# Context attention: value and output weights multiplied into one on the chip, weighted sums with tokens on the partitions

## The diff under test

The value and output weights of the context attention are multiplied once, at the start of the stage (the value weights are laid out transposed for that). The value projection uses the product, so the attention's weighted sums give the output directly. Their operands change places: the shares are held as weights and the values are streamed, and the result has tokens on the partitions. The bias row, which now is the value bias times the output weights plus the output bias, is put into the two banks first, and the sums accumulate on it; it is made on the chip, split into three bfloat16 terms. The output product and the two ScalarE copies ahead of it go, and the residual is added out of two banks in two halves. The strided attention keeps its way.

```diff
--- before.py
+++ after.py
@@ -65,6 +65,10 @@
 def again(G):
 
     return not (isinstance(G, int) and G == 0)
+
+
+def tiled(x):
+    return x.rearrange("p (t d) -> p t d", d=D)
 
 
 def is_zero(n):
@@ -849,6 +853,12 @@
             norm = [Norm(core, n + f"norm{j}", st, 1e-5, scalar=True) for j in range(2)]
             kept, tabled, zeros_ready, cleared = sem("kept"), sem("tabled"), sem("zeros_ready"), sem("cleared")
             zeros = sb("zeros", [P, GC])
+            merged, bias_all = sb("merged", [P, D]), sb("bias_all", [P, P])
+            bias_term = [sb(f"bias_term{i}", [P, D], BF16) for i in range(3)]
+            bias_rest, bias_sum = sb("bias_rest", [P, D]), sb("bias_sum", [P, D])
+            bias_spread, weights_merged, merged_ready, bias_split = (sem(n) for n in ("bias_spread", "weights_merged", "merged_ready",
+                                                                                      "bias_split"))
+            bias_placed = sem("bias_placed")
         q_bias = sb("q_bias", [P, 1])
         n_const = 6 if strided else 0
         const_loaded, const_ready = sem("const_loaded"), sem("const_ready")
@@ -973,8 +983,8 @@
                                 if b == 0:
                                     pe.wait_ge(q_ready, g + 1)
                                 at, to = v_row(b), bank(j, V[0])[:, v_col(b) * D:(v_col(b) + 1) * D]
-                            i = pe.matmul(to[at:at + K, :], cT[j][:, b * K:(b + 1) * K], core.weight(pre + "v"), start=True,
-                                          stop=True, skip_group_check=True)
+                            i = pe.matmul(to[at:at + K, :], cT[j][:, b * K:(b + 1) * K], core.weight("c_v") if strided else merged[:, :],
+                                          start=True, stop=True, skip_group_check=True)
                         i.then_inc(projected, 1)
 
                 def scores(G):
@@ -1029,13 +1039,17 @@
                         pe.wait_ge(v_ready, g + 1)
                         if again(G):
                             pe.wait_ge(router.placed, g - 1)
+                        else:
+                            pe.wait_ge(bias_split, 6)
+                        for e in range(2):
+                            core.put_row(pe, bank(j, HEADS[e])[:, 0:TG // 2 * D], pre + "bo")
                         for c in HALVES:
                             t, b = divmod(c, 2)
                             rows = slice(v_row(c), v_row(c) + S)
-                            i = pe.matmul(bank(j, HEADS[t % 2])[:, v_col(c) * S:(v_col(c) + 1) * S],
-                                          v[q][j][rows, v_col(c), :], shareT[j][rows, t // 2, S * b:S * (b + 1)],
-                                          start=True, stop=True, skip_group_check=True)
-                        i.then_inc(weighted, 1)
+                            i = pe.matmul(bank(j, HEADS[t % 2])[S * b:S * (b + 1), t // 2 * D:(t // 2 + 1) * D],
+                                          shareT[j][rows, t // 2, S * b:S * (b + 1)], v[q][j][rows, v_col(c), :],
+                                          start=False, stop=True, skip_group_check=True)
+                        i.then_inc(out_done, 1)
 
                 def output(G):
                     for j in range(2):
@@ -1075,7 +1089,8 @@
                         count_picks(2 * (m - 1) + q)
                     if pair_exists(last[0]):
                         heads(back, last[1])
-                        output(back)
+                        if strided:
+                            output(back)
                     if not strided and pair_exists(m):
                         project(front)
                         scores(front)
@@ -1085,6 +1100,13 @@
                 if strided:
                     pe.wait_ge(const_ready, 4)
                 else:
+                    pe.matmul(bank(0, OUT)[:, 0:D], core.weight("x_v"), core.weight("x_o"), start=True, stop=True,
+                              skip_group_check=True)
+                    pe.wait_ge(bias_spread, 1)
+                    core.put_row(pe, bank(0, OUT)[:, D:2 * D], "x_bo")
+                    pe.matmul(bank(0, OUT)[:, D:2 * D], bias_all[:, :], core.weight("x_o"), start=False, stop=True,
+                              skip_group_check=True).then_inc(weights_merged, 1)
+                    pe.wait_ge(merged_ready, 1)
                     pe.wait_ge(router.made, 1)
                 pair_bodies(pe, body)
                 if not strided:
@@ -1112,14 +1134,7 @@
                 def copy_heads(G, lanes):
                     for j in lanes:
                         act.wait_ge(weighted, 2 * G + j + 1)
-                        if strided:
-                            i = act.activation(oT[j][:, :], bank(j, HEADS[0]), ACT.Identity, bias=core.col(pre + "bv"))
-                        else:
-                            tiles = oT[j][:, :].rearrange("p (t e q) -> p t e q", e=2, q=P)
-                            for e in range(2):
-                                i = act.activation(tiles[:, :, e, :], bank(j, HEADS[e])[:, 0:TG // 2 * P].rearrange(
-                                    "p (t q) -> p t q", q=P), ACT.Identity, bias=core.col(pre + "bv"))
-                        i.then_inc(o_copied, 1)
+                        act.activation(oT[j][:, :], bank(j, HEADS[0]), ACT.Identity, bias=core.col(pre + "bv")).then_inc(o_copied, 1)
 
                 def exponentials(G, q):
                     if not strided:
@@ -1161,7 +1176,8 @@
                         without_gain(2 * (m - 1) + q)
                     if pair_exists(last[0]):
                         copy_shares(back)
-                        copy_heads(back, (0,) if strided else (0, 1))
+                        if strided:
+                            copy_heads(back, (0,))
                     if not strided and pair_exists(m):
                         queries(front)
                     if not strided and pair_exists(last[0]):
@@ -1255,7 +1271,14 @@
                                 dve.wait_ge(norm[j].step, norm[j].steps * G)
                             else:
                                 dve.wait_ge(norm[j].applied, G)
-                        dve.tensor_tensor(res[j][:, :], bank(j, OUT), stream[:, group(g)], ALU.add).then_inc(res_ready, 1)
+                        if strided:
+                            i = dve.tensor_tensor(res[j][:, :], bank(j, OUT), stream[:, group(g)], ALU.add)
+                        else:
+                            by_bank = lambda x: x.rearrange("p (t e d) -> p t e d", e=2, d=D)
+                            for e in range(2):
+                                i = dve.tensor_tensor(by_bank(res[j][:, :])[:, :, e, :], tiled(bank(j, HEADS[e])[:, 0:TG // 2 * D]),
+                                                      by_bank(stream[:, group(g)])[:, :, e, :], ALU.add)
+                        i.then_inc(res_ready, 1)
                     for j in range(2):
                         dve.wait_ge(res_ready, 2 * G + j + 1)
                         norm[j].on_vector_first(dve, G, res[j])
@@ -1286,8 +1309,28 @@
 
                 dve.tensor_scalar(q_bias[:, :], core.col(pre + "bq"), scale, None, ALU.mult).then_inc(const_ready, 1)
                 if not strided:
+                    dve.tensor_copy(bias_all[:, :], core.col("x_bv").to_broadcast([P, P])).then_inc(bias_spread, 1)
                     dve.memset(zeros[:, :], 0.0).then_inc(zeros_ready, 1)
+                    dve.wait_ge(weights_merged, 1)
+                    dve.tensor_copy(merged[:, :], bank(0, OUT)[:, 0:D])
+                    dve.tensor_copy(bias_rest[:, :], bank(0, OUT)[:, D:2 * D]).then_inc(merged_ready, 1)
                     router.prepare(dve)
+                    dve.wait_ge(merged_ready, 1)
+                    for i in range(3):
+                        if i:
+                            dve.wait_ge(bias_split, 2 * i)
+                        dve.tensor_copy(bias_term[i][:, :], bias_rest[:, :]).then_inc(bias_split, 1)
+                        dve.wait_ge(bias_split, 2 * i + 1)
+                        if i < 2:
+                            dve.tensor_tensor(bias_rest[:, :], bias_rest[:, :], bias_term[i][:, :], ALU.subtract).then_inc(bias_split, 1)
+                    row = core.rows[:, ROW_NAMES.index("x_bo"), :]
+                    dve.tensor_scalar(bias_sum[:, :], bias_term[0][:, :], core.ident[:, 0:1], None, ALU.mult).then_inc(bias_placed, 1)
+                    for i in (1, 2):
+                        dve.wait_ge(bias_placed, i)
+                        dve.scalar_tensor_tensor(bias_sum[:, :], bias_term[i][:, :], core.ident[:, i:i + 1], bias_sum[:, :], ALU.mult,
+                                                 ALU.add).then_inc(bias_placed, 1)
+                    dve.wait_ge(bias_placed, 3)
+                    dve.tensor_copy(row, bias_sum[:, :]).then_inc(bias_split, 1)
                 if strided:
                     dve.wait_ge(const_loaded, 16 * n_const)
                     dve.tensor_copy(seq_b[:, :], seq[:, :]).then_inc(const_ready, 1)
```

(1 more changed line is left out.)

## What the kernel has to compute

```python
def _L1_xattn_ref(q, k, v, Wq, bq, Wk, bk, Wv, bv, Wo, bo):
    query = q @ Wq + bq
    key_p = k @ Wk + bk
    value = v @ Wv + bv
    scores = jnp.einsum('bqd,bkd->bqk', query / jnp.sqrt(jnp.float32(D)), key_p)
    attn = jax.nn.softmax(scores, axis=-1)
    out = jnp.einsum('bqk,bkd->bqd', attn, value)
    return out @ Wo + bo
...
x = _layernorm(x + _L1_attn_ref(x, ...), axis=-1)
x = _layernorm(x + _L1_xattn_ref(x, ctx_1024, ctx_1024, ...), axis=-1)
x = _layernorm(x + _L1_ffn_ref(x, ...), axis=-1)
```

## Where the time went without the edit

| what | value |
|---|---|
| time, median of 3 runs (lowest to highest) | 2402.46 us (2401.25 to 2403.99) |
| profiled execution, its own time | 2403.42 us |
| span of its profile | 2401.6 us |
| TensorE busy over the span | 1883.0 us (78%) |
| context stage, about 1898 to 2178 us: one loop pass, 2034 to 2068 us | TensorE busy 28.66 of 34.00 us, VectorE 14.83, ScalarE 18.23, GpSimd 18.07 |
| granted TensorE clock in that pass | 0.85 of full speed |
| granted clock, 2175 to 2225 us, behind the stage | 0.50 to 0.53 |

### Its profile

How to read it: one execution, slowest core, us unless ns; L and a number is a source line. 1 busy time by engine, 2 the same in 40 slices (tenths; PEclk the granted TensorE clock), 3 DMA queues, 4 the chain that set the end, 5 groups by cost and what they waited for, 6 DMA issues and landing times. The chain is left out here.

```text
span 2401.6 us, 45906 instructions
## 1 busy us (share of the span) xinstructions
PE 1883.0 (78%) x15488; PEld 1410.5 (59%) x15488; DVE 1279.8 (53%) x4181; ACT 1022.8 (43%) x1800; POOL 632.0 (26%) x708
## 2 busy tenths in 40 slices
PE   6999996999997897867715999999466488872940
PEld 3767764677775676555514999999234355551620
DVE  4666665466665697455533333333587444441138
ACT  2545553555554343434411222222577355541213
POOL 0000000000000011256652333333222135555632
PEclk9999998999999897877757999999777788885975
DMA  3111111111110210111114666665210242201235
GB/s 129 41 31 35 39 27 28 56 37 43 44 39 22 72 60 20 56 49 42 42 33 151 191 191 191 190 191 163 77 53 18 78 89 88 79 19 29 66 93 155
DMA packets 157281, 183.55 MB, mean 76 GB/s; under 512 B 59897, under 2 KB 90213, under 8 KB 156922
## 3 DMA queue, kind: packets, MB, share of 16 engines
q1 hardware_dynamic: 140028, 157.87, 22.5%
q0 software_dynamic: 14848, 20.19, 2.6%
q10 hardware_dynamic: 2304, 4.20, 0.5%
HBM read 112.70 MB, written 37.98 MB: 63 GB/s over the span
## 5 line engine op out<-in xcount | busy, mean ns | idle before, releaser
L1940 POOL DMA_INDIRECT first_out<-gated_y,gated_xs x144 | 139.8, 971 | 282.0 <-DVE gated_y L2044 257.9
L2033 DVE TENSOR_TENSOR gated_hT<-psum,gated_gate 128x512 f32<-128x512 f32 x144 | 99.7, 692 | 207.4 <-PE psum L1976 207.4
L1571 POOL DMA_INDIRECT first_in<-first_rows,first_index x128 | 129.1, 1009 | 104.6 <-DVE first_index L1557 64.4
L1571 POOL DMA_INDIRECT second_in<-second_ticket,second_index x128 | 125.0, 976 | 101.5 <-DVE second_index L1557 61.3
L1976 PE MATMUL psum<-gated_xT,gated_wg 128*128 128x256 f32 x576 | 149.0, 381 | 1.7 <-DMA gated_wu<-in_e_wu 1.7
L1976 PE MATMUL psum<-gated_xT,gated_wu 128*128 128x256 f32 x576 | 148.7, 381 | 0.0
L1988 PEld LDWEIGHTS psum<-gated_wd,gated_hT 128*128 128x128 f32 x1152 | 139.9, 192 | 4.9 <-DVE gated_hT L2033 1.3
L1988 PE MATMUL psum<-gated_wd,gated_hT 128*128 128x128 f32 x1152 | 140.3, 275 | 0.9 <-DVE gated_hT L2033 0.9
L2018 ACT ACTIVATE gated_gate<-psum 128x512 f32<-128x512 f32 x144 | 86.0, 597 | 124.1 <-PE psum L1976 124.1
L1976 PEld LDWEIGHTS psum<-gated_xT,gated_wu 128*128 128x128 f32 x576 | 110.0, 191 | 15.1
L255 POOL TENSOR_TENSOR rotary_norm_rstd<-rotary_norm_var,half 128x4 f32<-128x4 f32 x16 | 16.2, 1010 | 384.7 <-DVE rotary_norm_var L210 384.7
(11 more groups left out here) (411 smaller groups left out, 4662.5 us busy)
## 6 DMA issues: line engine op xcount, KB each, us to landing
gated_wg<-in_e_wg SPq DMA_DIRECT2D x72, 256.0 KB, 3.1
gated_wu<-in_e_wu SPq DMA_DIRECT2D x72, 256.0 KB, 3.6
gated_wd<-in_e_wd SPq DMA_DIRECT2D x72, 256.0 KB, 2.9
gated_xs<-first_in SPq DMA_DIRECT2D x72, 130.0 KB, 2.4
recurrence_picks_rows<-first_out SPq DMA_DIRECT2D x16, 512.0 KB, 3.8
returned<-context_zeros SPq DMA_DIRECT2D x16, 512.0 KB
last_rows<-returned SPq DMA_DIRECT2D x16, 512.0 KB, 4.4
strided_cT<-in_ctx_last SPq DMA_DIRECT2D x16, 320.0 KB, 3.3
```

Of the source, the lines that this page charges most:

```text
L1571: pool.indirect_dma_start(array, bass.IndirectOffsetOnAxis(ap=self.index[q][j][:, k, t:t + 1].bitcast(U32), axis=0), what, None, **bounds) ...
L1940: pool.indirect_dma_start(returned, bass.IndirectOffsetOnAxis(ap=xs[u][:, t, D:D + 1].bitcast(U32), axis=0), y[u % 2][:, t, :], None, boun ...
L2033: dve.tensor_tensor(hT[u % 2][:, 2 * m:2 * m + 2, :].rearrange("p k q -> p (k q)"), up_bank(m), gate[m][:, :], ALU.mult).then_inc(h_ready, 1)
```

## Timing with the edit

New time over old: 0.9866, so faster.

The changed kernel takes 2370.15 us (median of 4 runs, 2368.78 to 2370.97), beside 2403.22 us for the kernel before: a ratio of 0.9866, 95% interval 0.9854 to 0.9878. It is 33 us faster, where 16 us were forecast, and lies outside the range. Its profiled execution took 2369.71 us, with a span of 2367.5 us, against 2403.42 us and 2401.6 us before.

A forecast was written before the change was run, and what follows sets the result against it. The prediction took TensorE to bound the context stage. Its savings, 1.5 + 6 x 1.7 + 2.5 = 14 us and up to 2 more from earlier normalisation, led to 2386 us, range 2376 to 2395.

The forecast's parts named there:

- The low stretch lasts as long as before, so that the projections behind it run slowly instead.: Context loop, TensorE's lower clock: stretch length unchanged, projections behind it slow; loop gains about 1.3 to 2 us per pass.
- The new sums take 2.0 to 2.6 us per pass at the full clock.: Weighted sums on TensorE: 32 instructions, 2.0 to 2.6 us; with 0.4 us for bias rows, 2.4 to 3.0 us.
- What the removed work saves: First sum to query product: 1.2 to 1.8 us less at full clock, 1.7 to 3 us at the lower.
- The last pass: Last context pass, at the lower clock throughout: gives 2 to 3 us, which go through to GpSimd's last sends.
- The wait for the placed picks: TensorE's wait for the chosen places ahead of the sums, 17.3 us in all: stays.
- merging the weights: Start of the context stage: paid under the loads there, about zero.
- VectorE's two half additions: Residual addition on VectorE in two halves: costs some 0.15 us per group.
- GpSimd has over 5 us of slack per pass.: Context loop: GpSimd has over 5 us of slack per pass, while TensorE bounds the stage.
- The rival: New sums do not overlap, 107 ns per instruction (213 low), start adds a few microseconds: 2408 us; slower given 0.03.

## Looking back

### Why the prediction was wrong: the clock gave more than the work that was removed

**The main cause.** In the kernel before, TensorE's clock fell to its lower level once in every pass of the context loop, in the idle gaps ahead of the weighted sums, and with the change less time was spent there. Before, 10.3 us of a 34.24 us pass were low (granted clock 0.85 over the pass); after, 3.5 or 6.7 us of 29.2 to 30.5 us (0.94 or 0.89) in the five passes from the second to the sixth of the loop. The first passes, 33.91 us before and 31.51 us after, had about 10 us low in both. Filling the idle gaps with useless products (float32 products of constants that nothing reads) keeps the clock up. With two gaps filled, the loop passes of the kernel before ran at a granted clock of 1.00 and the kernel went from 2402.25 to 2379.55 us. The changed kernel needed a third gap filled for that, ahead of the router's hidden layer, and went only from 2370.15 to 2366.91 us. So the lower clock cost 22.7 us before and, by the medians, 3.2 us after (there the intervals overlap, 0.9866 and 0.9855 of the time before, each within 0.002): a difference of about 19.5 us. Between the two filled kernels the change is worth 12.6 us. (By the ratios, each to the kernel before of its own series, the three are about 24, 3 and 11 us.) Seven loop passes of the traces say the same: 237.54 us before, 212.16 us filled; 208.72 us after, 204.35 us filled. Of the 28.8 us that they won, 7.8 us are there with the gaps filled and 21.0 us go with the clock.

**"The low stretch lasts as long as before, so that the projections behind it run slowly instead."** This is the step that failed, and the larger one. It put the six loop passes at 1.7 us each; they became 24.5 us shorter, 4.1 us each. In some passes the projections do run low (first query product 2.07 us), but in others the first one already runs at the full clock (1.13 us), although the same wait of 2.6 us lies ahead of the sums; before, it ran partly low in every loop pass (1.24 to 1.46 us). The first query products of two passes of the changed kernel that follow each other, and the first bias row ahead of the second:

```profile
1972.58 2.07 PE L968 MATMUL psum<-context_xT,w 128*128 128x512 f32 x2
...
1999.92 0.59 PE L121 MATMUL psum<-rows,ones_b 128*128 128x256 bf16 x2 [2.59 <-DVE second_index L1600]
...
2003.10 1.13 PE L968 MATMUL psum<-context_xT,w 128*128 128x512 f32 x2
```

The stretch is not a fixed tax that any work behind the gap pays. Nor does it shrink with each piece of work: with the product's work put back behind the new sums the kernel took 2397.05 us, with the old sums but no product 2389.79 us. The one part alone gave 5.2 us and the other 12.5 us, both together 32 us. The Trainium skill, TensorE: Matmul & The Clock Gate, section "Why this matters for your kernels", advises to leave no long idle gaps between bursts of matmuls; the trace agrees, as with the gaps filled the clock stayed up. The gaps here, 1.27 and 2.58 us, are shorter than the one that section warns of, and the clock fell all the same; here the measurement counts. What sets the length of a stretch once it has begun is not settled by these runs.

**The new sums take 2.0 to 2.6 us per pass at the full clock.** Too high: a lane takes 0.60 us, 1.2 us per pass, and sums and bias rows 1.84 us, against 2.4 to 3.0 us forecast. I took the value product, which has the same 128 streamed columns but all 128 rows of the array, as a bound, and added for an order that puts sums with the same output partitions together. The rows show neither for products that use a quarter of the array: 16 instructions of 128 columns are 2048 columns in 0.60 us, 0.29 ns each, where the full-array query product needs 0.43 us for an instruction of 512 columns, 0.84 ns each. With the sums of a quarter put next to each other, two and two, it was still 0.62 us, and the kernel 2372.99 us. The Trainium skill, TensorEngine Tiling (Array Packing), section "Tiling Modes", has a 64x64 mode of four independent tiles. The 2.9 times between 0.84 and 0.29 ns would fit overlap of that kind, but the runs do not show whether the quarters overlap or a product of a quarter is short by itself.

**What the removed work saves.** The kind was right: output product and copies left the path. The first pass, which ran this part at the full clock before and after, became 2.5 us shorter, with 4.27 us down to 1.84 us in this part; 1.2 to 1.8 us was forecast, and the difference is the new sums' size. At the lower clock it is 7.86 us down to 3.18 us (the forecast had misread the first as 7.65 us), 4.7 us where at most 3 was forecast. The last pass was to give 2 to 3 us; the seventh loop interval, from the seventh hidden layer of the router to the eighth, became 4.3 us shorter. The wait for the placed picks stayed as said, and merging the weights cost nothing visible: TensorE's first transposition still waits for the router's loads, and VectorE has made the bias row before its first keys. VectorE's two half additions take 0.76 us per group where the whole one took 0.69 us, 0.07 us more and not 0.15 us.

**"GpSimd has over 5 us of slack per pass."** True before, but only at the lower clock, and the change uses up the rest. GpSimd sends four transfers, 1.28 us each, between the placing of the picks and the normalisation's factor. Before, the factor then waited 4.97 us for VectorE's variance; with the gaps of the kernel before filled, 1.30 to 1.45 us; in the changed kernel at most 0.37 us, and with all its gaps filled not at all, at 29.14 us per pass. This fits the 2.4 us of removed work shortening a full-clock pass only from 30.61 to 29.14 us, 1.47 us, about the wait that was left. No run made the transfers shorter to test it. It would also keep the loss to the lower clock small in the changed kernel, since passes with 3.5 us low take 29.15 to 29.5 us, almost what the filled kernel takes.

**The rival.** Sums so slow that nothing was won did not appear in any run. An instruction of the new sums took 38 ns at the full clock (0.60 us for 16), not 107 ns.

### What to carry to other kernels

Look at the granted clock of one loop pass before pricing work taken from it: if the clock falls once per pass, the removed work may also shorten the low stretch, and one part of a change can look worth little until the other is made too. A cheap test is to fill the waits with useless products; where that alone speeds the kernel up, as by 23 us here, the gap is the thing to work on. And ask which engine has the next longest chain between the same two events: here GpSimd's slack of 5 us was gone after one change, most of it with the clock.

### What the runs showed of the hardware that I had not expected

- Useless matmuls in waits made a kernel with TensorE busy for 28.9 of 34.2 us about 1% faster (2402.25 to 2379.55 us). Of two gaps of about 1.3 and 2.6 us, with some short bfloat16 products between them, the second brought a fall of the clock in each pass.
- Filling only those two gaps in the changed kernel left low time behind a gap of 1.4 us in five passes of seven (hidden layer 8.99 to 10.36 us instead of 7.51 us), where the changed kernel without filling had it in one; filling that gap too took the kernel from 2375.22 to 2366.91 us.
- Float32 products on a quarter of the array (64 rows, 64 output partitions) cost 0.29 ns per streamed column and instruction, in either order of quarters tried, against 0.84 ns on the full array. The weight loads between them kept pace: the 16 of a lane took 0.42 us.
